# Loads on one queue in another order, taps between table functions, five gate jobs unsplit, parts in pairs

**Trace summary.** How to read it: one execution, slowest core, us unless ns; L and a number is a source line. 1 busy time by engine, 2 the same in 40 slices (tenths; PEclk the granted TensorE clock), 3 DMA queues, 4 the chain that set the end, 5 groups by cost and what they waited for, 6 DMA issues and landing times.

```text
span 253.8 us, 3796 instructions; the slowest of 8 cores (249.5 to 253.8 us)
## 1 busy us (share of the span) xinstructions
PE 232.1 (91%) x1284; PEld 180.1 (71%) x1284; DVE 160.5 (63%) x411; ACT 129.2 (51%) x219; POOL 113.2 (45%) x104
## 2 busy tenths in 40 slices
PE   7866999975999999999999999999999999998982
PEld 7766678564787777676878777776777667776771
DVE  1439686399566655768575757485474828658762
ACT  2582955632634358668254275456366645244420
POOL 6403403993092627290080594567384556130110
PEclk9997999957699999999999999999999999999998
DMA  5999999993548087869649296989869797980001
GB/s 143 297 291 371 324 255 330 325 304 136 173 160 298 34 245 253 278 218 271 227 138 307 92 302 241 294 288 318 271 243 322 288 311 241 322 311 26 0 4 50
DMA packets 10120, 59.03 MB, mean 233 GB/s; under 512 B 1718, under 2 KB 2254, under 8 KB 3310
## 3 DMA queue, kind: packets, MB, share of 16 engines
q1 hardware_dynamic: 8750, 57.13, 68.4%
q10 hardware_dynamic: 720, 0.82, 1.1%
q0 software_dynamic: 624, 0.77, 1.0%
HBM read 57.73 MB, written 0.66 MB: 230 GB/s over the span
## 4 chain that ended last, share of the span: by engine, by line
PE 68%; DMA 12%; DVE 10%; ACT 4%; issue 4%; ACTq 1%; DVEq 0%
PE bank L1004 22%; PE bank L1061 15%; DMA d_all<-in_d_row 6%; DMA ring<-in_w_gate 6%; PE bank L1023 5%; PE bank L1017 4%; PE bank L1025 4%; PE bank L1024 4%; DVE acc L676 4%; PE bank L1051 3%; PE bank L1080 3%; PE bank L1090 2%; DVE coef L841 2%; ACT L568 1%; PE bank L1124 1%
## 5 line engine op out<-in xcount | busy, mean ns | idle before, releaser
L676 DVE SCALAR_TENSOR_TENSOR acc<-bank,taps,acc 128x128 f32<-128x128 f32 (+2 forms) x240 | 85.9, 358 | 68.4 <-ACT acc L549 61.7
L1004 PEld LDWEIGHTS bank<-xt,ring 128*128 128x128 f32 x640 | 89.6, 199 | 36.8 <-issue 22.7
L1004 PE MATMUL bank<-xt,ring 128*128 128x132 f32 (+2 forms) x640 | 93.4, 294 | 7.5 <-DVE acc L676 7.3
L409 POOL TENSOR_TENSOR g_lo<-ring,g_hi 128x1024 fp32r<-128x1024 f32 x28 | 65.7, 2367 | 11.3 <-ACT g_hi L402 11.3
L549 ACT ACTIVATE acc<-bank,taps 128x128 f32<-128x128 f32 (+2 forms) x80 | 36.4, 459 | 62.2 <-PE bank L1004 61.3
L1061 PE MATMUL bank<-ring,yt 128*128 128x512 f32 x112 | 57.4, 594 | 0.0
L531 POOL TENSOR_TENSOR y<-y,sgate 128x512 f32<-128x512 f32 x15 | 19.2, 1280 | 82.3 <-DVE y L868 60.1
L402 ACT ACTIVATE g_hi<-ring 128x1024 fp32r<-128x1024 f32 x28 | 29.3, 1050 | 26.8 <-DMA ring<-in_w_gate 25.2
L1023 PE MATMUL bank<-g_hi,x_hi 128*128 128x512 f32 x56 | 28.2, 503 | 4.3 <-issue 3.0
L1024 PE MATMUL bank<-g_lo,x_hi 128*128 128x512 f32 x56 | 22.9, 409 | 0.0
L1025 PE MATMUL bank<-g_hi,x_lo 128*128 128x512 f32 x56 | 22.8, 407 | 0.0
(11 more groups left out here) (178 smaller groups left out, 229.3 us busy)
## 6 DMA issues: line engine op xcount, KB each, us to landing
ring<-in_w_gate SPq DMA_DIRECT2D x16, 1024.0 KB, 7.2
ring<-in_w_hs SPq DMA_DIRECT2D x16, 1024.0 KB, 11.9
ring<-in_w SPq DMA_DIRECT2D x16, 1024.0 KB, 10.5
ring<-in_w_bc SPq DMA_DIRECT2D x4, 1024.0 KB, 17.2
ring<-in_w_base SPq DMA_DIRECT2D x1, 1024.0 KB, 16.9
wra_s<-in_w_ra ACTq DMA_DIRECT2D x1, 272.0 KB, 18.4
xs<-in_x_win ACTq DMA_DIRECT2D x1, 256.0 KB, 4.5
wdt_s<-in_w_dt SPq DMA_DIRECT2D x1, 256.0 KB, 6.3
```

The source lines that it names most:

```text
L409: pool.tensor_tensor(g_lo[j % 2][:, ks, :], ring_of(s, ("gate", GATE_JOBS[j]))[:, ks, :], g_hi[j % 2][:, ks, :].bitcast(F32), ALU.subtract ...
L676: dve.scalar_tensor_tensor(out=a, in0=tile_bank(s, t)[:, older:older + reach(t) + CH], scalar=s.taps[:, t, k:k + 1], in1=a, op0=ALU.mult, ...
L1004: mm = pe.matmul(tile_bank(s, t)[:, 0:width], w[:, k, jj * P:(jj + 1) * P], s.xt[:, k, WIN - width:WIN], start=(k == 0), stop=(k == KD - 1))
```

**Timings so far.**

| before | |
|---|---|
| median of 3 runs | 255.5 us (255.41 to 275.43) |
| the profiled execution: its time, and its span on the slowest core | 255.5 us, 253.8 us |
| spans of the 8 cores | 249.5 to 253.8 us |
| TensorE, busy | 232.1 us, 91% |
| VectorE, ScalarE, GpSimd, busy | 160.5, 129.2, 113.2 us |
| DMA | 59.03 MB, 233 GB/s mean |
| a plain gate job on the chain of waits (L1017, 8 matmul records) | 3.43 us |
| one matmul of a split gate job there at full clock (L1023 to L1025, 12 a job) | 0.23 us |
| TensorE busy, 69 to 240 us | 167.1 of 171 us |

**Task.**

```python
xn = layernorm(x)                                # x: 1 x 1024 x 512, float32
proj = xn @ in_proj_w.T                          # 512 -> gate 8192, hBC 10240, dt 128
gate, hBC, dt = split(proj)
hBC = silu(causal_conv1d(hBC, conv_w, conv_b))   # depthwise, 4 taps and a bias
hs, B, C = split(hBC)                            # hs: 128 heads of 64, B and C: 8 groups of 128
dt = softplus(dt + dt_bias); A = -exp(A_log)
y = ssm(hs * dt, A * dt, B, C) + D * hs          # Mamba2 scan over chunks of 128
y = group_rmsnorm(y * silu(gate)) * norm_weight  # 8 groups of 1024
s = y @ out_proj_w.T                             # 8192 -> 512
g = silu(xn @ W_base.T + b_base + lora_of_top_2_of_8_experts(xn))
return x + s * g
```

**Modification.** SyncE issues all the early loads, in one queue; the loads of the second part of x, of `cols`, taps, `d_row` and the router weights had been ScalarE's. The taps of the first 16 tiles are a load of their own. ScalarE's first taps of tiles 0 to 3, which had stood behind the last table function, stand between them, and VectorE's taps of these tiles move forward by one tile. `PLAIN_JOBS` takes the place of `AHEAD` in the gate jobs, so that the fourth job (gate 3) and the fifth (the base weights) are plain too. The parts of a gate job are issued two k at a time, at jj = 0 and 2, and those of the output projection at jj = 1 and 3. Six more warming transposes stand behind each of the two groups of turned x. The rest of the diff touches only a branch (`scan_part`) that the flag leaves out here.

```diff
+PLAIN_JOBS = 5
 def high_half(act, j, half):
-            if AHEAD <= j < len(GATE_JOBS):
+            if PLAIN_JOBS <= j < len(GATE_JOBS):
...
 def low_half(pool, j, half):
-            if AHEAD <= j < len(GATE_JOBS):
+            if PLAIN_JOBS <= j < len(GATE_JOBS):
...
 def sync(sp):
-                    if before == "gate" and gate_no(m) > AHEAD:
-                        sp.wait_ge(g_lo_done, 2 * (gate_no(m) - AHEAD))
+                    if before == "gate" and gate_no(m) > PLAIN_JOBS:
+                        sp.wait_ge(g_lo_done, 2 * (gate_no(m) - PLAIN_JOBS))
...
             sp.dma_start(xs[0:OWN0, 0, :], x_win[0:OWN0]).then_inc(x_in[0], 16)
+            sp.dma_start(xs[:, 1, :], x_win[OWN0:WIN]).then_inc(x_in[1], 16)
+            sp.dma_start(s.cols[:], cols).then_inc(small_in, 16)
             sp.dma_start(wdt_s[:], w_dt).then_inc(wdt_in, 16)
+            sp.dma_start(s.taps[:, 0:BCT, :], taps[:, 0:BCT, :]).then_inc(taps_in, 16)
             for n in range(RING):
                 load(n)
+                if n == 1:
+                    sp.dma_start(wra_s[:], w_ra).then_inc(wra_in, 16)
+                if n == 3:
+                    sp.dma_start(s.taps[:, BCT:NTAPS, :], taps[:, BCT:NTAPS, :]).then_inc(tables_in, 16)
+                    sp.dma_start(s.d_all[:], d_row.to_broadcast([P, H])).then_inc(tables_in, 16)
 def gpsimd(pool):
-            for half in range(2):
-                low_half(pool, AHEAD, half)
 def scalar(act):
-            act.dma_start(xs[:, 1, :], x_win[OWN0:WIN]).then_inc(x_in[1], 16)
-            act.dma_start(s.cols[:], cols).then_inc(small_in, 16)
-            act.dma_start(s.taps[:], taps).then_inc(tables_in, 16)
-            act.dma_start(s.d_all[:], d_row.to_broadcast([P, H])).then_inc(tables_in, 16)
-            act.dma_start(wra_s[:], w_ra).then_inc(wra_in, 16)
...
             act.activation(u[:], az[:], ACT.Exp, scale=-1.0).then_inc(act_step, 1)
+            act.wait_ge(taps_in, 16)
+            act.wait_ge(zeros_made, 2)
+            first_tap(0)
             act.wait_ge(v, V_W)
             act.activation(lw[:], w1[:], ACT.Ln).then_inc(act_step, 1)
+            first_tap(1)
             act.wait_ge(act_step, 5)
             act.activation(inv_w[:], lw[:], ACT.Exp, scale=-1.0).then_inc(act_step, 1)
-            act.wait_ge(tables_in, 32)
-            act.wait_ge(zeros_made, 2)
-            for t in range(4):
-                first_tap(t)
+            first_tap(2)
+            first_tap(3)
...
-            for half in range(2):
-                high_half(act, AHEAD, half)
             gate_silu(2)
 def vector(dve):
             step_of(dve.scalar_tensor_tensor(out=az[:], in0=w1[:], scalar=-1.0, in1=u[:], op0=ALU.add, op1=ALU.subtract))
+            conv(0)
             dve.wait_ge(act_step, 6)
             after_last()
             step_of(dve.tensor_tensor(az[:], az[:], inv_w[:], ALU.mult))
-            more_tap(0, 0)
+            more_tap(1, 0)
...
-            more_tap(2, 2)
+            more_tap(3, 2)
...
             assert done == V_WPREV
-            conv(3)
 def gate_part(n, k):
-                if j < AHEAD:
+                if j < PLAIN_JOBS:
...
 def tensor(pe):
+            def keep_warm(n):
+                for _ in range(n):
+                    pe.transpose(bank[0][:, 0:P], ident[:], ident[:])
+
+            keep_warm(WARM)
             for i, (rows, at) in enumerate(SLOTS):
...
+                keep_warm(WARM_BETWEEN)
...
-                    if n is not None:
+                    if n is not None and jj % 2 == 0:
                         gate_part(n, jj)
+                        gate_part(n, jj + 1)
...
-                    if live(q - 2):
+                    if live(q - 2) and jj % 2 == 1:
+                        out_part(q - 2, jj - 1)
                         out_part(q - 2, jj)
```

More of the change, by code:

```diff
@@ L347, in main_part @@
         x_in = [sem(f"x_in{i}") for i in range(2)]
-        wdt_in, small_in, tables_in, wra_in, late_in = (sem(f"{n}_in") for n in ("wdt", "small", "tables", "wra", "late"))
+        wdt_in, small_in, taps_in, tables_in, wra_in, late_in = (
+            sem(f"{n}_in") for n in ("wdt", "small", "taps", "tables", "wra", "late"))
         ident_made, consts_made, masks_made, pick_made = (sem(f"{n}_made") for n in ("ident", "consts", "masks", "pick"))
@@ L374, in main_part @@
         WARM = 40
+        WARM_BETWEEN = 6
         TURN0 = 2
@@ L394, in high_half @@
         def high_half(act, j, half):
-            if AHEAD <= j < len(GATE_JOBS):
+            if PLAIN_JOBS <= j < len(GATE_JOBS):
                 item = ("gate", GATE_JOBS[j])
                 wait_item(act, s, item)
-                if j >= AHEAD + 2:
+                if j >= PLAIN_JOBS + 2:
                     act.wait_ge(gate_psum, j - 1)
@@ L404, in low_half @@
         def low_half(pool, j, half):
-            if AHEAD <= j < len(GATE_JOBS):
+            if PLAIN_JOBS <= j < len(GATE_JOBS):
                 ks = slice(half * KD // 2, (half + 1) * KD // 2)
-                pool.wait_ge(g_hi_done, 2 * (j - AHEAD) + half + 1)
+                pool.wait_ge(g_hi_done, 2 * (j - PLAIN_JOBS) + half + 1)
                 pool.tensor_tensor(g_lo[j % 2][:, ks, :], ring_of(s, ("gate", GATE_JOBS[j]))[:, ks, :],
@@ L638, in scalar @@
             act.activation(x_hi[:], s.xt[:, :, OWN0:WIN], ACT.Copy).then_inc(x_hi_done, 1)
-            for half in range(2):
-                high_half(act, AHEAD, half)
             gate_silu(2)
+            act.wait_ge(tables_in, 32)
             for q in range(STEPS):
@@ L728, in vector @@
             step_of(dve.tensor_tensor(az[:], az[:], inv_w[:], ALU.mult))
-            more_tap(0, 0)
+            more_tap(1, 0)
             after_last()
             step_of(dve.tensor_tensor(az[:], lw[:], az[:], ALU.subtract))
-            more_tap(0, 1)
+            more_tap(1, 1)
             after_last()
@@ L735, in vector @@
             assert done == V_DT
-            more_tap(0, 2)
+            more_tap(1, 2)
             after_last()
             step_of(dve.tensor_scalar(step[:], dth[:], s.a_neg[:], STEP_FLOOR, ALU.mult, ALU.max))
-            more_tap(1, 0)
+            more_tap(2, 0)
             after_last()
@@ L743, in vector @@
             step_of(dve.tensor_scalar(grid[:], grid[:], -GRID_MAGIC, None, ALU.add))
-            more_tap(1, 1)
+            more_tap(2, 1)
             after_last()
             step_of(dve.tensor_tensor(step[:], step[:], grid[:], ALU.subtract))
-            more_tap(1, 2)
+            more_tap(2, 2)
             after_last()
@@ L752, in vector @@
             assert done == V_SUMS
-            more_tap(2, 0)
+            more_tap(3, 0)
             after_last()
@@ L759, in vector @@
             step_of(dve.tensor_scalar(lw[:, before], w1[:, before], w1[:, end], None, ALU.subtract))
-            more_tap(2, 1)
+            more_tap(3, 1)
             after_last()
@@ L1013, in gate_part @@
                         pe.wait_ge(gate_taken, j)
-                if j < AHEAD:
+                if j < PLAIN_JOBS:
                     if k == 0:
                         wait_item(pe, s, item)
-                    mm = pe.matmul(GATE[:], s.xt[:, k, OWN0:WIN], ring_of(s, item)[:, k, :], start=(k == 0), stop=(k == KD - 1))
+                    mm = pe.matmul(GATE[:], s.xt[:, k, OWN0:WIN], ring_of(s, item)[:, k, :], start=(k == 0),
+                                   stop=(n < BASE and k == KD - 1))
                 else:
                     if k % 2 == 0:
-                        pe.wait_ge(g_lo_done, 2 * (j - AHEAD) + k // 2 + 1)
+                        pe.wait_ge(g_lo_done, 2 * (j - PLAIN_JOBS) + k // 2 + 1)
                         pe.wait_ge(x_lo_done, 1)
@@ L1024, in gate_part @@
                     pe.matmul(GATE[:], x_hi[:, k, :], lo, start=False, stop=False)
-                    mm = pe.matmul(GATE[:], x_lo[:, k, :], hi, start=False, stop=(n < BASE and k == KD - 1))
+                    mm = pe.matmul(GATE[:], x_lo[:, k, :], hi, start=False, stop=(k == KD - 1))
                 if k == KD - 1:
@@ L1135, in tensor @@
             pe.wait_ge(ident_made, 2)
-            for _ in range(WARM):
-                pe.transpose(bank[0][:, 0:P], ident[:], ident[:])
+            def keep_warm(n):
+                for _ in range(n):
+                    pe.transpose(bank[0][:, 0:P], ident[:], ident[:])
+            keep_warm(WARM)
             for i, (rows, at) in enumerate(SLOTS):
@@ L1637, in scan_part @@
         proj_done, tap_done, conv_step, silu_done = (sem(n) for n in ("proj_done", "tap_done", "conv_step", "silu_done"))
-        ones_made, picked, rows_in = sem("ones_made"), sem("picked"), sem("rows_in")
+        rows_set, rows_in = sem("rows_set"), sem("rows_in")
         prev_turned, own_turned = sem("prev_turned"), sem("own_turned")
@@ L1705, in scan_sync @@
             load_carry(1)
-            sp.wait_ge(picked, 4)
+            sp.wait_ge(rows_set, 5)
             for q in range(2):
                 load_rows(sp, q)
```

(5 more changed lines are left out.)

**Forecast.** TensorE was taken as the limit, busy 232.1 of 253.8 us, its idle time mostly ahead of 62 us. Gains 1.3 + 6.4 + 2 - 0.9 + 2 = 10.8 us gave 244.7 us, range 240.5 to 250.0.

**After the run.** Run time went up by 5.7%.

| | before | after |
|---|---|---|
| median of 13 runs each | 273.11 us (255.41 to 275.65) | 269.99 us (269.58 to 277.66) |
| ratio of the times, after to before, 95% interval | | 1.057 (1.054 to 1.059): 5.7% slower |
| the profiled execution: its time, and its span on the slowest core | 255.5 us, 253.8 us | 269.66 us, 267.8 us |
| TensorE busy | 232.1 us | 251.6 us on core 0, 226.9 us on core 7 |
| granted clock, mean of a core | 0.963 to 0.984 | 0.878 to 0.881 on six cores, 0.987 and 0.992 on two |

The ratio leaves out every execution in which the four cores of one die were over 1% behind the other four, or whose time was over 1.5% above the fastest: it sets the three executions of the kernel before at 255.4 to 256.2 us (its other ten took 272 to 276 us) against five of the kernel after near 270 us, whose 13 were all above 269 us, so the medians alone read the other way round.

The account below looks back on a forecast made before the run.

Parts of the forecast that it names:

- The clock should stay near full once the idle time is gone: First step of the main loop: 7.5 us at granted clock 0.59 would run near full; 2 us counted as saved.
- The two unsplit gate jobs: First step of main loop: without GpSimd's four passes VectorE saves 4.4 and 2.1 us, so 6.4; plain jobs cost 0.9.
- The opening: Before the main loop: taps loaded early and placed between table functions end four convolutions earlier; 1.3 us saved.
- Pairing the gate parts: Between 69 and 240 us: a job's last part ends one projection earlier; of 4 us idle time, 2 saved.
- The other side: Main loop starts earlier but waits for weights, DMA engines being full until 50 us; most gain given back, 253 us.

Follow-up runs that it names:

- single parts: Kernel after with parts of the gate jobs and output projection issued one k at a time again: 249.31 us on one chip, 268.29 us on another.

**Why the prediction was wrong: the clock, not the order of the work.**

The prediction was 244.7 us, from a sum of 10.8 us of gain; measured were 269.99 us, 5.7% slower. The main cause is the granted clock of TensorE. In every one of the 19 executions of the kernel after, in two comparisons, between two and eight cores had a mean clock of 0.84 to 0.89; in the two that were profiled this was a stretch of some 160 us at 0.81. Those cores mostly take 265 to 270 us, while cores of the same execution at full clock take 245 to 251 us. Where two cores alone were slowed, it cost 19 us in the profiled execution (265.25 us beside 246.2 us) and 20 us on the mean of six. It is not a wait, a queue or the order of the instructions: with one operand of the tile projections and gate jobs replaced by zeros, and all else as it was, the same kernel took 249.58 us on the chip on which it took 268.92 us with real data, and no core came to the low level. The Trainium skill, "TensorE: Matmul & The Clock Gate", Part 1, describes this as a limit on peak current that takes the whole die to 13/16 of its clock once three of its cores run dense matmuls, and says that zeros as operands do not trip it. By that rule all four cores of a die would be slowed together. The traces agree on the level (0.81) and on the zeros; they differ on who is slowed, since the page names a whole die and here pairs of cores were slowed, as cores 2 and 3 at a mean of 0.876 with cores 0 and 1 of the same die at 0.99.

Point by point:

- **The clock should stay near full once the idle time is gone.** This is the step that failed. It counted with the half clock that follows idle time (0.59 from 61.5 to 69 us before), and that did go away: 1.00 from 58 to 69 us on a core at full clock. For this it counted 2 us of gain; what the clock brought was a loss of some 20 us. It left out that a further level was there, 0.81, of which the profile before had no row, although one of its three times pointed to it: 275.43 us beside 255.5 and 255.41 us. That spread of 20 us beside two times 0.1 us apart was the warning, and neither the range nor the rivals had a case for it. The kernel before was at this level as well, in 10 of 13 executions of this comparison (judged by their times, 272 to 276 us) and, beside the experiments, in 5 of 9 on one chip and 7 of 7 on another, where it took mostly 271 to 276 us. So the 5.7% set a kernel without the low level against one with it. Without the level the kernel after would be at about 249.4 us (with zeros, or with single parts): faster, but 4.7 us short of the 244.7 us that were forecast, for the reasons below.
- **The two unsplit gate jobs: 6.4 us, less 0.9 us.** The mechanism is shown. Without GpSimd's passes the two VectorE operations of 4.67 and 2.35 us take 0.29 and 0.23 us; with the two jobs split again (rest of the change kept) others take 1.39 and 2.27 us, TensorE is at 0.69 from 58 to 69 us, and the kernel takes 255.4 us, the time of the kernel before (ratio 1.001). On the core that was profiled these two ended at 56.93 and 59.53 us, 0.15 and 0.03 us after GpSimd's passes did. The Trainium skill, "SBUF — State Buffer", "SBUF: two separate sides", has a reason that fits: VectorE and GpSimd share a pair of ports that one of them holds for a whole instruction; the trace agrees with these ends. The size was too large: the two jobs, with the clock behind them, had been put at 6.4 + 2 - 0.9 = 7.5 us, and with them split again 6.0 us were lost (255.4 beside 249.4 us); measured at full clock the whole change is worth 5.4 us (249.4 us with zeros or with single parts, 254.8 us before), which is the same within the spread of such runs (254.1 to 256.4 us). The sum had been read on core 3, the most delayed of the eight; on core 4 of the kernel before, the operations that were held took 2.15 and 2.38 us, 4.5 us together and not 7.0.
- **The opening: 1.3 us.** Not there at the end. With the old opening put back the cores at full clock took 246.2 us on one chip, those of the kernel after 246.2 us on another, where the kernel before took 251.2 and 251.0 us. On core 3 of both kernels the eighth projection does start earlier, 24.85 us instead of 26.71 us, but now it stands behind an idle stretch of 1.97 us, and the plain gate job behind it takes 4.62 us instead of 3.60 us (granted clock over it 0.77 instead of 1.00). The tile after that starts 0.2 us earlier on core 3, and 0.7 us earlier on the mean of the eight cores (31.8 instead of 32.5 us), half of what was counted.
- **Pairing the gate parts: 2 us.** About 0.5 us at most. TensorE is idle 4.0 us of 166 us with pairs, 3.5 us without; the cores at full clock took 246.2 us with pairs and 246.7 us without on the same chip.
- **The other side: the loop waits for its weights.** Not seen: on two cores at full clock no wait of TensorE's matmuls was ended by a load. TensorE's transpose of `hmix`, just behind the tiles of that stretch, came at 59.7 us instead of 65.3 us (means of the cores at full clock), and of these 5.6 us 4.8 us are left at the end (246.2 beside 251.0 us).

Shown, then: the low level costs 19 to 20 us where it lasts some 160 us, it comes with real data in the matmuls and not with zeros, and the order of the work is 2.1% faster without it (0.979, 0.974 to 0.983, with single parts). Not shown: whether the change itself brings the level more often. In the two comparisons in which both kernels ran with real data, the kernel before was free of it in 7 of 22 executions and the kernel after in none of 19; were the two alike, this would come about in some 1 of 100 cases (an estimate from these counts, taken as independent). That points to the change, but to no part of it. On one more chip the kernel before was free of it in 18 of 19, the version with single parts in 4 of 4 and the one with the split jobs in 10 of 10, but the kernel after itself was not run there with real data. The versions with the opening or the split jobs put back also ran on a chip on which the kernel before was never free, and their counts tell nothing of it. One thing narrows it: in four of the five profiles with the level it began at about 17 us, over 25 us ahead of anything that the two plain jobs and the pairs change, so there these two parts did not bring it; in the first comparison it began at 54 us, behind them. That a shorter idle stretch lets more cores draw at once is a guess.

**What to carry to other kernels.**

When the times of a kernel on all cores lie in two groups, find out from the clocks of the cores what the upper group is before forecasting: a change that fills TensorE's idle time may be judged against the lower one. Look at every core, not the slowest alone: the two cores at full clock in the profiled execution (247.1 and 245.3 us, beside 249.5 to 253.8 us of the eight cores before) showed that the order of the work was faster, without any experiment. And the operation that GpSimd holds up was another one from core to core here, so size the gain on several cores.

**What the runs showed of the hardware.**

- The granted clock has a level of 0.81 beside 0.5 and 1, and it comes to pairs of cores (0 and 1, 2 and 3, and so on): one pair in some executions, up to all four in others. It lasted 158 to 161 us in each of the five profiles that have it, from 54 to 213 us of the kernel in one and from about 17 to 177 us in the others, and then the full clock came back at the same load; neighbouring cores stayed at full clock under the same program. Two executions of the kernel before had a pair or two of cores at a mean of 0.80 to 0.81, with spans of 284 us, so there it lasted nearly throughout; these were not profiled.
- It hangs on the data: 0 of 18 executions with zeros (4 of them on a chip where all 12 executions with real data beside them, of the kernel after and its version with single parts, had it). It differed from chip to chip too: the kernel before had it in 1 of 19, 5 of 9 and 7 of 7 executions on three chips, and by its times in 10 of 13 of the first comparison.
- At 0.81 the split matmuls started 0.263 us apart instead of 0.231 us, 14% more, and a core whose clock was there for some 160 us lost 19 us, 12% of it.
- Beside GpSimd's passes of 2.37 us over SBUF, VectorE operations that otherwise take 0.17 to 0.3 us took up to 4.67 us, while VectorE's taps, which read a bank of the matmuls, kept their 0.36 us.
